# Offset convolution on sixteen 32x32 tiles straight from the image; sampling loop with rows outside and images inside

**Profile.** How to read it: one execution, slowest core, us unless ns; L and a number is a source line. 1 busy time by engine, 2 the same in 40 slices (tenths; PEclk the granted TensorE clock), 3 DMA queues, 4 the chain that set the end, 5 groups by cost and what they waited for, 6 DMA issues and landing times.

```text
span 405.3 us, 15111 instructions
## 1 busy us (share of the span) xinstructions
PE 302.3 (75%) x6469; PEld 209.4 (52%) x6470; DVE 323.9 (80%) x628; ACT 246.5 (61%) x364; POOL 198.5 (49%) x221
## 2 busy tenths in 40 slices
PE   0489965495784189998989999899998898993450
PEld 0455422121331047777757777577776677772450
DVE  5671798528699718999989999899999899996266
ACT  1011663041562148888868888788888788883355
POOL 9000244994850004666646666466666467766000
PEclk9989998696885559999999999999999999998585
DMA  8850000874816342110001001110111000000005
GB/s 254 175 109 3 2 0 8 235 218 130 209 48 114 92 105 79 49 30 29 28 3 50 29 3 30 28 28 26 29 29 30 3 5 3 20 7 0 2 0 207
DMA packets 15147, 24.81 MB, mean 61 GB/s; under 512 B 5498, under 2 KB 6273, under 8 KB 15045
## 3 DMA queue, kind: packets, MB, share of 16 engines
q1 hardware_dynamic: 11573, 18.43, 17.0%
q0 software_dynamic: 1360, 3.31, 3.3%
q10 hardware_dynamic: 2150, 2.12, 2.2%
HBM read 8.62 MB, written 5.83 MB: 36 GB/s over the span
## 4 chain that ended last, share of the span: by engine, by line
PE 37%; ACT 28%; DVE 13%; issue 7%; DMA 6%; SPq 6%; POOL 1%; ACTq 1%; DVEq 1%; POOLq 0%
ACT hx L972 17%; PE ps L685 10%; PE ps L816 10%; ACT zreg L1055 8%; PE ps L618 5%; PE ps L698 4%; SPq L464 3%; DVE prod L1358 2%; PE ps L825 2%; SPq L362 2%; DMA hy<-xpad 1%; DMA x_sb<-in_x 1%; DVE x_sb L1453 1%; PE ps L629 1%; DVE prod L1223 1%
## 5 line engine op out<-in xcount | busy, mean ns | idle before, releaser
L588 POOL TENSOR_TENSOR prod<-prod 128x416 f32<-128x416 f32 x128 | 134.9, 1076 | 116.6 <-DVE prod L1358 116.6
L1358 DVE TENSOR_TENSOR prod<-ps,hy 128x480 f32<-128x480 f32 (+1 forms) x256 | 137.6, 600 | 13.5 <-PE ps L825 10.7
L825 PE MATMUL ps<-zreg,hx 64*64 64x96 f32 x4608 | 114.1, 248 | 0.0
L825 PEld LDWEIGHTS ps<-zreg,hx 64*64 64x64 f32 x4608 | 102.0, 133 | 7.6 <-issue 0.2
L972 ACT ACTIVATE hx<-ps 128x576 f32<-128x576 f32 x131 | 78.2, 648 | 45.0 <-PE ps L816 30.3
L1059 ACT ACTIVATE hx<-hx,rbias 128x1152 f32<-128x1152 f32 x64 | 81.1, 1267 | 0.0
L1366 DVE TENSOR_REDUCE areg<-prod 128x32 f32<-128x448 f32 x128 | 72.7, 608 | 0.5 <-POOL prod L588 0.4
L685 PE MATMUL ps<-preg,sel 26*128 26x288 bf16 x260 | 42.9, 283 | 28.7 <-ACT zreg L1055 17.9
L816 PE MATMUL ps<-wzp,sreg 128*128 128x144 bf16 x512 | 43.6, 229 | 0.0
L685 PEld LDWEIGHTS ps<-preg,sel 26*128 26x128 bf16 x260 | 20.0, 92 | 44.3 <-issue 30.1
L1055 ACT ACTIVATE zreg<-ps 128x576 f32<-128x576 f32 x64 | 42.2, 659 | 0.0
(11 more groups left out here) (172 smaller groups left out, 363.9 us busy)
## 6 DMA issues: line engine op xcount, KB each, us to landing
scratch<-zreg SPq DMA_DIRECT2D x12, 240.0 KB, 4.2
sreg<-scratch SPq DMA_DIRECT2D x12, 192.0 KB, 2.4
out<-x_sb SPq DMA_DIRECT2D x8, 256.0 KB, 2.1
x_sb<-in_x SPq DMA_DIRECT2D x3, 512.0 KB, 4.8
sreg<-scratch SPq DMA_DIRECT2D x4, 336.0 KB, 3.2
zreg<-xpad POOLq DMA_DIRECT2D x15, 66.0 KB, 3.9
zreg<-xpad SPq DMA_DIRECT2D x15, 66.0 KB, 3.9
areg<-xpad POOLq DMA_DIRECT2D x15, 66.0 KB, 2.6
```

Of the source, the lines that this page charges most:

```text
L588: pool.tensor_tensor(slots[:, :, 0:2 * moved], slots[:, :, 0:2 * moved], slots[:, :, 2 * KEPT:6 * KK], ALU.add).then_inc(folded, 1)
L825: return pe.matmul(g_ps(g, h)[u * W:(u + 1) * W, k - TAPS[h][0], :, :], hx[s, (t + u) % 4, k, :], z_sb[s, y + u + k // 3:y + u + k // 3 + ...
L1358: mul = vector.tensor_tensor(pv[:, n0:n1], gv, wv[:, n0:n1], ALU.mult)
```

**Timings so far.**

| what | value |
|---|---|
| median of 3 runs | 408.48 us |
| the profiled execution, its time / its span | 407.05 us / 405.3 us |
| granted TensorE clock, mean | 0.895 |
| busy: PE, DVE, ACT, POOL | 302.3, 323.9, 246.5, 198.5 us |

**Task.**

```python
x = x + two_3x3_convs_with_attention_maps(_gn(x))    # first branch
x = x + _dcnv2(_gn(x))                               # second branch

def _dcnv2(x, ...):
    offs = _conv3x3(x, offset_w, offset_b).reshape(Nb, KK, 2, Hh, Ww)
    off_y, off_x = offs[:, :, 0], offs[:, :, 1]
    mask = 2.0 * jax.nn.sigmoid(_conv3x3(x, mod_w, mod_b))
    sy = off_y + hy[None, None, :, None] + kyy[None, :, None, None]
    sx = off_x + wx[None, None, None, :] + kxx[None, :, None, None]
    # bilinear gather of x at (sy, sx), times mask
    out = jnp.einsum('nckhw,ock->nohw', sampled, w) + bias[None, :, None, None]
    # batch norm over (0, 2, 3), then relu
```

**Modification.** The offset convolution runs in two steps of four 8-row chunks. Each step is 9 taps x 16 matmuls of 32x32 tiles (4 images x 4 chunks) that read the padded image itself; the replicas go. Each image's result is evicted, and the bf16 parts are made from it channel-first, stored to `scratch` and loaded into `px`; the second transposition goes. z rows are fp32 matmuls of 32x64 tiles from the padded image, one row for all four images at once; the split image, its stores and its loads go. z sits in a ring of 10 rows (and 2 rows that repeat the first two, closed by a DMA after rows 10, 20 and 30). The loop's order becomes rows outside, images inside; the eight lead rows are made once, and half a z row for four images is made in each of the first 56 iterations. The codes of the far tiles are worked out inside the loop, in iterations 8 to 22.

```diff
-            def conv2_chunk(c):
-                pe.wait_ge(rep2_ready[c], 16 * (len(SYNC_ROWS2) + len(ACT_ROWS2)))
...
-                for dx in range(3):
-                    for b in range(B):
-                        mm = pe.matmul(ps[b * C:(b + 1) * C, c % 2 * BANK:(c % 2 + 1) * BANK], woff[:, dx, :],
-                                       rows[:, b, :, dx:dx + W], start=dx == 0, stop=dx == 2,
-                                       tile_position=(0, b * C))
+            def conv2_taps(s, taps):
+                for t in taps:
+                    dy, dx = t // 3, t % 3
+                    for j in range(SPREAD):
+                        r = step_chunk(s, j) * CH_ROWS + PAD_T - 1 + dy
+                        for b in range(B):
+                            at = (B * s + b) * BANK
+                            mm = pe.matmul(ps[j * C:(j + 1) * C, at:at + BANK], woff[b * C:(b + 1) * C, t, :],
+                                           xpad[b * C:(b + 1) * C, r:r + CH_ROWS, dx:dx + W],
+                                           start=t == 0, stop=t == KK - 1, tile_position=(b * C, j * C))
+            def z_rows(n, at, c0, c1):
+                for g in range(2):
+                    for b in range(B):
+                        mm = pe.matmul(ps[g * W:(g + 1) * W, b * BANK + at:b * BANK + at + c1 - c0],
+                                       xpad[b * C:(b + 1) * C, n + g * HH, 1:1 + W], wz[b * C:(b + 1) * C, c0:c1],
+                                       start=True, stop=True, tile_position=(b * C, g * W))
+            def lead(n):
+                pe.wait_ge(off_saved, B)
+                for eng_leads, saved in ((DVE_LEADS, lead_low), (ACT_LEADS, lead_saved)):
+                    done = sum(m < n for m in eng_leads)
+                    if done:
+                        pe.wait_ge(saved, done)
+                z_rows(n, 0, 0, KW).then_inc(lead_made, 1)
...
+            pe.wait_ge(norm2, 2)
+            conv2_taps(0, range(KK)).then_inc(cv_ready, 1)
+            pe.wait_ge(norm2, 4)
+            conv2_taps(1, range(0, 3))
+            turn_step(0)
+            conv2_taps(1, range(3, 5))
+            pe.wait_ge(wz_loaded, 16 * 4)
+            for n in range(3):
+                conv2_taps(1, range(n + 5, n + 6))
+                lead(n)
+            conv2_taps(1, range(KK - 1, KK)).then_inc(cv_ready, 1)
+            for n in range(3, ZLEAD - 2):
+                lead(n)
+            turn_step(1)
+            for n in range(ZLEAD - 2, ZLEAD):
+                lead(n)
+            pe.wait_ge(px_ready[0], 16 * (1 + PX_DMAS))
...
-            for b in range(B):
-                pe.wait_ge(xs_loaded, b * (32 * NQ) + 32)
...
-                for y in range(0, HH, 2):
+            for i in range(NT // 2):
+                t, y, b = 2 * i, i // B * 2, i % B
+                if t == NT // 2:
+                    pe.wait_ge(px_ready[1], 16 * PX_DMAS)
+                pe.wait_ge(dist_ready, t + 3)
+                if 0 < i <= MAKERS:
+                    pe.wait_ge(zrow_saved, i)
...
+                if i < MAKERS:
+                    n, at = made_rows(i)
+                    z_rows(n, KK * HALF, at, at + ZH).then_inc(zrow_made, 1)
+                pe.wait_ge(hx_ready, t + 3)
+                if b == 0 and y + 4 in CLOSES:
+                    pe.wait_ge(ring_closed, 16 * ((y + 4) // ZRING))
@@ sync: stores and loads of the parts, one queue
+            for s in range(STEPS):
...
+                for q, done in enumerate((high_ready, mid_ready, parts_ready)):
+                    sync.wait_ge(done, B * (s + 1))
+                    for j in range(SPREAD):
+                        sync.dma_start(turned_parts[j].rearrange("(k q b) n -> k q b n", k=KK, q=NPART)[:, q],
+                                       parts[s][j * C + KK:j * C + 2 * KK, q, :, :]).then_inc(parts_stored, 16)
+                for j in range(SPREAD):
+                    g, at = j // 2, (2 * s + j % 2) * BANK
+                    sync.wait_ge(parts_stored, 16 * SPREAD * NPART * (s + 1))
+                    sync.dma_start(px[g * NXP:(g + 1) * NXP, :, at:at + BANK],
+                                   turned_parts[j].rearrange("(k r) n -> r k n", k=KK)).then_inc(px_ready[s], 16)
@@ scalar
+            save_conv2(0)
+            save_offsets(0)
+            vertical(0)
+            for n in ACT_LEADS[:1]:
+                save_lead(n)
+            save_conv2(1)
+            for n in ACT_LEADS[1:3]:
+                save_lead(n)
+            save_offsets(1)
+            for n in ACT_LEADS[3:]:
+                save_lead(n)
+            vertical(1)
...
+                if i == 2:
+                    act.wait_ge(px_ready[1], 16 * PX_DMAS)
@@ vector
+            split_step(0)
+            for n in DVE_LEADS[:2]:
+                lead_row(n)
+            vertical_weights(0)
+            for n in DVE_LEADS[2:]:
+                lead_row(n)
+            split_step(1)
+            vertical_weights(1)
+            for s in range(STEPS):
+                reaches(s)
+            vector.wait_ge(hy_ready, STEPS * 3 * 2)
@@ gpsimd
+            for s in range(STEPS):
+                for b in range(B + 1):
+                    if b < B:
+                        pool.wait_ge(cv_saved, B * s + b + 1)
+                        pool.tensor_copy(parts[s][:, 0, b, :], offc[:, s, b, :]).then_inc(high_ready, 1)
+                    if b > 0:
+                        pool.wait_ge(rest_ready, B * s + b)
+                        pool.tensor_copy(parts[s][:, 1, b - 1, :], rest[:, b - 1, :]).then_inc(mid_ready, 1)
```

More of the change, by code:

```diff
@@ L41 @@
 GW = KK * G3
-ZPIECE = 10
-ZLEAD = 6
-ZSLOTS = HH + ZLEAD
+ZLEAD = 8
+ZRING = 10
+ZROWS = HH + 4
+ZSLOTS = HH + 6
+STEPS = 2
 KEPT = 14
@@ L228, in conv_deform_kernel @@
         parts_ready = sem("parts_ready")
-        tp_ready = sem("tp_ready")
-        tp_saved = sem("tp_saved")
-        px_ready = sem("px_ready")
+        px_ready = [sem(f"px_ready{s}") for s in range(STEPS)]
         mod_ready = sem("mod_ready")
@@ L329, in conv_deform_kernel @@
         ROOT_IN, ROOT_OUT, ROOT_TMP = 40, 44, 48
[L330 to L337, removed]
+        PX_DMAS = SPREAD
+        NLATE = 2 * B + 3
+        NORM2 = ((0, 17), (30, 49), (17, 30), (49, H))
         NORM1 = (17, 34, 49, H)
@@ L340, in conv_deform_kernel, with step_chunk, made_rows @@
         block = ctx.enter_context(nc.Block())
+        def step_chunk(s, j):
+            return 2 * s + j % 2 + 4 * (j // 2)
+        def made_rows(i):
+            return 2 * (i // B) + ZLEAD + i % B // 2, i % 2 * ZH
+        MAKERS = B * (ZROWS - ZLEAD) // 2
+        CLOSES = tuple(n for n in range(ZRING, ZROWS, ZRING))
         def att_piece(s, j, dy):
@@ L353, in att_pieces @@
             return 2 * s + min(j + 1, 2), 2 * s + max(j - 1, 0)
[L355 to L364, removed]
         def turn_rows(eng, s, pieces):
@@ L448, in load_piece @@
[L448 to L465, removed]
@@ L484, in _ @@
[L484 to L491, removed]
-            with sync.Fori(1, B) as b:
-                for q in range(NQ):
-                    sync.wait_ge(zrow_made, b * HH + ((q + 1) * CH_ROWS - HH + 2))
-                    sync.sem_inc(load_turns, 1)
-                    sync.wait_ge(xs_loaded, b * (32 * NQ) + 32 * q)
-                    sync.sem_inc(load_turns, 1)
-                    load_piece(b, q)
+            sync.dma_start(px[SELK - 2:SELK, :, :], d["prow"].bitcast(bf16)).then_inc(px_ready[0], 16)
@@ L726, in _ @@
             keep_clock(4)
-            for c in range(NCH):
-                conv2_chunk(c)
-                if c >= 1:
-                    turn_chunk(c - 1)
-                if c in (4, 6):
-                    parts_quarter(c // 2 - 2)
-            turn_chunk(NCH - 1)
-            parts_quarter(NQ - 2)
-            def keep_clock_short(n):
-                for _ in range(n):
-                    pe.matmul(ps[:, 5 * BANK:6 * BANK], identh[0:SELK, :], tpart[0:SELK, 0:BANK],
-                              start=True, stop=True)
@@ L753, in _ @@
-            pe.wait_ge(off_saved, NCH)
-            distance(0, 0, PAIR_BANKS[0])
-            pe.wait_ge(reach_read, 1)
-            distance(0, 1, PAIR_BANKS[1])
-            def z_row(n, u, bank=6):
-                for i in range(2):
-                    mm = pe.matmul(z_ps(u, bank), xs_sb[:, ds(n * P128, P128)], wzp[:, i, :],
-                                   start=i == 0, stop=i == 1)
-                return mm
-            pe.wait_ge(wzp_ready, 4)
-            keep_clock_short(3)
+            pe.wait_ge(norm2, 2)
@@ L769, in sample @@
+            for n in range(ZLEAD - 2, ZLEAD):
+                lead(n)
+            pe.wait_ge(px_ready[0], 16 * (1 + PX_DMAS))
+            pe.wait_ge(lead_low, len(DVE_LEADS))
+            pe.wait_ge(lead_saved, len(ACT_LEADS))
+            for u in range(2):
+                distance(0, u, PAIR_BANKS[u])
             def sample(out, w, z):
@@ new lines, in _, with tap @@
+            for i in range(NT // 2):
```

(110 more changed lines are left out.)

446 lines of the change are left out of this document (115 added, 331 removed).

**Predicted.** It took the preparation as bound by copies, splits and transfers, the loop by nearly full VectorE: 408.5 - 20 - 9 - 3 + 4 = 380 us, with 2 us allowed for a cold clock: 382 us, range 371 to 395.

**After the run.** Run time went down by 9.6%.

| | before | after |
|---|---|---|
| median, all runs | 409.02 us (10 runs) | 372.75 us (10 runs, 367.01 to 379.50) |
| ratio | | 0.9044, 95% interval 0.8992 to 0.9095 |
| profiled execution: time / span | 407.05 / 405.3 us | 373.73 / 371.7 us |
| VectorE's first and last `weigh` starts | 152.7 / 367.7 us | 125.2 / 333.8 us |
| busy PE, DVE, ACT, POOL | 302.3, 323.9, 246.5, 198.5 | 283.3, 300.0, 239.0, 174.3 |

The account below looks back on a forecast made before the run.

Parts of the forecast that it names:

- the preparation: Between the second normalisation and the sampling loop: bound by copies, splits and transfers; the change was to save 20 us.
- the estimate of the loop's start: End of the preparation: the loop was to start on VectorE at about 131 us, 20 us less; called the softest term.
- The first convolution step: Offset convolution: each of its two steps was to take 10.5 to 14 us, depending on the clock.
- 24 stores and 8 loads in one queue: Preparation: these transfers share one queue, a reason given for calling the 20 us the softest term.
- a cold clock: At the loop's start: 2 us allowed, taking the sum of 380 us to the predicted 382 us.
- The three changes of image: Sampling loop: each change of image costs 3.0 us, three times, and was to disappear, saving 9 us.
- The shorter pair: Sampling loop: z rows from small fp32 tiles shorten TensorE's part; about 3.2 us a pair, only 2 to 3 us gained.
- the far codes: Far-tile codes moved into the loop on VectorE: were to cost 3 to 4 us there.
- the loop's limit: Sampling loop: VectorE, nearly full with 37.2 + 19.9 us of work in 59 us, was to stay the limit.
- The ring's copies: Sampling loop: copies with four pairs of slack, about 13 us, were to stay hidden.
- The tail: Behind the loop: was to stay as it was.
- The opposite case: Half clock through both convolution steps, step 1's chain past 155 us, loop pair 3.3 us: about 413 us; slower given 0.04.

**Why the prediction was right in its direction and too small in its size.**

The forecast was 382 us, 371 to 395; by the ratio the change gives 369.4 us, a gain of 39 us where 26 were forecast. The direction and the two places (preparation first, loop second) were right. In the two profiled executions the gain is 33.6 us, and the miss of some 7 us against the forecast lies all in the preparation; where the other 5.5 us of the 39 lie is not shown.

- **Main cause: the preparation, which was forecast at 20 us and measured 27.5** (VectorE's first `weigh` 152.7 us before, 125.2 after; 29.0 us counted from the second normalisation, up to which the change leaves the chain of work as it was). The change takes away three supply paths of the loop's start. Counted from the normalisation, z rows made from the image alone moved the start by 7.2 us; replicas left out for five of eight convolution chunks by 5.8; 24 of the 27 regrouping transfers left out, on top of the z rows, by 5.3 more; all three together by 19.6. Of the other 9.4 us, 5.7 are VectorE's far-tile codes: put back before the loop, with everything else of the change kept, they delayed its first product by that much. The last 3.7 us are not isolated.
- **The step that failed is the estimate of the loop's start, 131 us: it put the offsets' way through HBM and the lead rows too late.** The estimate started the convolution at 72 us, had the offsets of step 0 back from HBM at about 110 and the lead rows done near 119. The kernel started the convolution at 73.6, had those loads done by 102.5 us and VectorE's last lead row at 112.2. The first convolution step took 9.8 us (10.5 to 14 assumed), and three lead rows ran between the second step's taps; how the 7 us between 119 and 112.2 divide between these causes is not shown, since the estimate did not say how its 119 was added up. What came behind was sized well: 12 us forecast, 13.1 measured for the second split, vertical weights and reaches (112.2 to 125.3 us).
- **Some of this miss is chance.** The 9.8 us were at a granted clock of 1.00; in another execution of the same code (the kernel with single loads per tap) the step took 12.4 us at 0.77, inside the 10.5 to 14.
- **The subtraction compared two different events.** It took a VectorE time of after from the 150.8 us of TensorE's first sampling matmuls; VectorE's own first product before was at 152.7, so 1.9 us were lost.
- **"24 stores and 8 loads in one queue" was a fair worry, and the queue was just in time.** With 72 single loads in place of 8 the kernel lost 11.5 us, so the number of issues in that queue matters. With 8, the last issue was at 126.4 us and no transfer is on the chain of waits; but ScalarE waited 4.5 us for that load, and what it then made was ready at 135.05 us, when TensorE began to use it at 135.10.
- **The loop came out near its forecast by luck.** With the 2 us allowed for a cold clock the forecast was 9 + 3 - 4 - 2 = 6 us, and 6.4 were measured (215.0 us before, 208.6 after), but from other terms. The three changes of image, 3.0 us each, went as said: 9 us. The shorter pair (3.25 to 3.15 us, 63 times) gave 6 to 7 us for the 3 forecast; the far codes took 5 for 4; the first pairs took 1.6 for 2; and a stop of TensorE that nobody had foreseen took 2.8 us.
- **VectorE was not the loop's limit before, as the forecast had it.** When the z rows took 0.53 us more of TensorE (1.15 for 0.62 us, z rows from the image one image at a time), the pair grew by the same 0.53 us to 3.78 and VectorE waited 67 us. The 3.25 us of before were a round: distances 0.65, z rows 0.62, evictions 1.19 and 0.55, the rest waits. With eight 32x64 tiles side by side the z part is 0.52 us and the pair 3.15. The limit lies now just above VectorE's own: in the last iterations, which make no z row, VectorE starts a pair every 3.11 us.
- **The far codes cost 0.34 us in each of 15 iterations, 5 us for the 3 to 4 forecast.** Put back before the loop they delay its first product by 5.7 us: the move neither won nor lost a measurable time.
- **The ring's copies did stay hidden as data**, and no wait on them is on the chain. The tail stayed, as said (0.3 us more). Of the 2 us for a cold clock 1.5 are seen: TensorE waits much of the time from 99 to 125 us, its granted clock is 0.50 (1.2 GHz) from 113 to 120 us, 0.53 to 124, 0.67 to 134 and 1.00 (2.4 GHz) behind that, and the first pair takes 4.6 us for 3.15.
- **The opposite case** (a half clock through the convolution, 413 us) did not come: TensorE ran on from 73.6 us without waiting for transfers, with a granted clock of 1.00 from 73 to 98 us, where before it had 0.77 from 76 to 118 us and 0.56 from 118 to 152.

**What to carry to other kernels.**

Where several transfers, splits and regroupings feed one starting point, shorten each alone and all together, and count every start from the last event that the edit cannot touch. Read off the profile's own zero, the three paths here gave 9.5, 5.8 and 3.1 us alone and 21.2 together, as if each hid the others' gain; counted from the second normalisation they gave 7.2, 5.8 and 5.3, and 19.6 together, which is nearly their sum. Lay an operand out so that the matmul can read what already lies in SBUF with many small tiles at once, and choose the loop's order for it: the fp32 z rows of one image at a time, on two tiles side by side, cost 52.5 us in the loop, and with the rows of four images at once the loop got 6.4 us shorter. Compare the same event of the same engine before and after when a stage's gain is worked out, and check a forecast stage by stage: the loop's total was near here although the pair's gain was twice what was forecast and a stop of TensorE was left out.

**What the runs showed of the hardware.**

- **Small tiles run side by side.** 16 records of the z matmul (32x144, fp32) took 0.52 us with eight tiles (4 images x 2 halves), and the same number took 1.15 us with two tiles at a time, both at the full granted clock (1.00 from 134 to 137 us and from 218 to 222 us). In the second case the two tiles also read the same 32 partitions, so the runs do not say which of the two, fewer tiles or shared partitions, made it slower. The Trainium skill, TensorEngine Tiling (Array Packing), section Key Properties, says that different tiles can load weights and multiply in parallel; the trace agrees: the mean record is 307 ns long in the loop of the kernel after (window 246 to 305 us), so 16 of them one after another would be 4.9 us.
- **TensorE stopped for over 2 us right behind a bulk copy that it doesn't use.** The second ring copy (1152 KB, SBUF to SBUF, about 218 to 222 us, all 16 DMA engines busy from 219 to 221) is followed by a stop of TensorE in the middle of an iteration's taps:

```profile
221.17 0.97 PE ps L693 x35
222.13 2.37 issue
224.50 1.06 PE ps L693 x37
```

  The profile's "issue" alone doesn't prove that nothing was waited for: the 2.19 us that the same chain calls so at 103.0 us end with VectorE's copy of the fifth lead row (103.8 to 105.1), which TensorE waits for by its program. Here the program has TensorE test one semaphore between the two halves of the taps, raised by VectorE's products, and those had ended at 221.9 us. The other two kernels with the ring and the turned loop have the stop too, after the same 35 of an iteration's 72 matmul records and right behind the same copy (2.22 us at 220.6, 2.40 us at 237.0, VectorE's products over 0.9 us earlier in both); the kernel before has none. The first and the third copy of the kernel after, as large and as fast (5.5 to 5.8 us from issue to landing), are not followed by one. Behind the stop the granted clock fell (0.70 from 224.5 to 228 us; 0.50 and 0.51 for 5 us in the other two), so that it cost 2.8 us in the kernel after and 4.8 and 5.0 us in the others. In the 6 to 10 us around the second copy one packet of the instruction queue moves in each of the three kernels; around the first copy of the kernel after two do in 10 us. That the program's next instructions were late behind the copy is argued from this and was not tested. The Trainium skill, Runtime: NRT & Kernel Launch, section Instruction fetch mechanics, has TensorE's instructions come in 16 KiB blocks by DMA and calls the cost mostly hidden; here, if that is the cause, 2.2 to 2.4 us once were not.
- **Transfers to few partitions can hold up those behind them.** Twelve of 20 KB a partition to two partitions each, ahead of the replicas, stretched the first replica's landing from 4.0 to 24.9 us. Whether the few partitions or the 480 KB did it was not tested.
- **Unchanged code moved by microseconds with the granted clock.** The same convolution step of 288 records on 32x32 tiles took 9.8 us at a granted clock of 1.00 and 12.4 us at 0.77, and the second normalisation, which no change here touches, came between 65.4 and 69.1 us; of that spread the clock is a part, and the rest is not explained.
